# Target attention on 8 cores: where the second score piece stands, and transfers of two steps

**Profile.** One profiled execution on the slowest core, in us unless ns is written; L12 is line 12 of the kernel. 1 busy time (PEld: TensorE's weight loads), 2 busy tenths in 40 slices (PEclk: granted clock), 3 DMA queues, 4 the chain that ended last, 5 costly groups with the idle time before them and its releaser, 6 DMA issues.

```text
span 122.0 us, 3800 instructions; the slowest of 8 cores (117.2 to 122.0 us)
## 1 busy us (share of the span) xinstructions
PE 82.0 (67%) x1543; PEld 56.5 (46%) x1543; DVE 75.5 (62%) x88; ACT 44.3 (36%) x157; POOL 28.9 (24%) x88
## 2 busy tenths in 40 slices
PE   0468588308991999193687956652969982799553
PEld 0223125204880576172655844432726862687532
DVE  4508967784949943993179769900696049744820
ACT  4220089962028002900037025300281048356720
POOL 5405995050006000600041014000140006041400
PEclk9999999975699599999869999997555999999998
DMA  1989999999999999999999997999500000000000
GB/s 44 262 252 331 333 299 336 320 346 323 348 355 321 342 340 343 345 337 324 356 332 247 339 305 274 264 324 309 197 0 5 0 5 3 22 5 5 0 16 5
DMA packets 4640, 27.17 MB, mean 223 GB/s; under 512 B 528, under 2 KB 912, under 8 KB 1936
## 3 DMA queue, kind: packets, MB, share of 16 engines
q1 hardware_dynamic: 4624, 26.95, 67.7%
HBM read 26.81 MB, written 0.13 MB: 221 GB/s over the span
## 4 chain that ended last, share of the span: by engine, by line
PE 40%; DVE 18%; issue 15%; ACT 12%; DMA 7%; POOL 4%; DVEq 1%; SPq 1%; ACTq 0%; POOLq 0%
PE ps_scores L535 20%; DVE xT L290 12%; PE ps_ctx L566 11%; DMA mask_in<-mask 7%; ACT keys L444 6%; PE ps_scores L543 4%; ACT probs L408 3%; DVE negmax L294 3%; ACT weights L201 2%; PE ps_y L596 2%; POOL masked L207 1%; POOL keys L265 1%; PE ps_trans L589 1%; PE ps_ctx L573 1%; DVE probsT L304 1%
## 5 line engine op out<-in xcount | busy, mean ns | idle before, releaser
L290 DVE STREAM_TRANSPOSE xT<-x 128x2048 f32<-128x2048 f32 (+4 forms) x28 | 56.5, 2054 | 7.7 <-DMA x<-hist 7.7
L535 PE MATMUL ps_scores<-xT,keys 128*32 128x128 f32 (+4 forms) x544 | 30.4, 369 | 20.3 <-DVE xT L290 17.3
L201 POOL COPY weights<-probsT 32x104 f32<-32x104 f32 (+2 forms) x60 | 15.5, 259 | 77.7 <-DVE probsT L304 75.6
L535 PEld LDWEIGHTS ps_scores<-xT,keys 128*32 128x32 f32 x544 | 17.7, 122 | 29.6 <-issue 27.6
L566 PE MATMUL ps_ctx<-x,weights 128*32 128x128 f32 x760 | 27.9, 299 | 2.3 <-DVE weights L201 1.2
L566 PEld LDWEIGHTS ps_ctx<-x,weights 128*32 128x32 f32 x760 | 24.0, 122 | 5.4 <-issue 4.8
L408 ACT ACTIVATE probs<-ps_scores,negmax 128x416 f32<-128x416 f32 (+3 forms) x10 | 5.4, 538 | 46.9 <-DVE negmax L294 46.9
L201 ACT COPY weights<-probsT 32x104 f32<-32x104 f32 (+2 forms) x78 | 20.8, 266 | 1.9 <-DVE probsT L304 0.9
L294 DVE TENSOR_REDUCE negmax<-ps_scores 128x1 f32<-128x417 f32 (+3 forms) x10 | 5.0, 502 | 23.0 <-PE ps_scores L543 21.6
L304 DVE STREAM_TRANSPOSE probsT<-probs 128x416 f32<-128x416 f32 (+3 forms) x10 | 5.2, 520 | 7.6 <-ACT probs L408 7.4
L444 ACT COPY keys<-x 32x128 f32<-32x128 f32 (+1 forms) x20 | 7.4, 370 | 4.1 <-POOL keys L265 3.8
(11 more groups left out here) (66 smaller groups left out, 48.1 us busy)
## 6 DMA issues: line engine op xcount, KB each, us to landing
x<-hist SPq DMA_DIRECT2D x14, 1024.0 KB, 15.9
x<-hist SPq DMA_DIRECT2D x7, 1152.0 KB, 18.8
x<-hist SPq DMA_DIRECT2D x5, 512.0 KB, 9.2
x<-consts SPq DMA_DIRECT2D x1, 384.0 KB, 3.6
x<-hist SPq DMA_DIRECT2D x1, 384.0 KB, 10.2
x<-hist SPq DMA_DIRECT2D x1, 256.0 KB, 9.8
mask_in<-mask SPq DMA_DIRECT2D x1, 200.0 KB, 8.4
y<-y_out SPq DMA_DIRECT2D x1, 64.0 KB, 1.5
```

Source lines behind the costliest of these rows:

```text
L201: last = engine_copy(dst[QUAD * a:QUAD * (a + 1), t0 - base:t1 - base, tile, a, :], probsT[u % 2][QUAD * tile:QUAD * (tile + 1), t0:t1, a, :])
L290: nc.vector.transpose(xT[g % 2][:, c0:c1], x[k][:, c0:c1]).then_inc(xT_ready, 1)
L535: last = nc.tensor.matmul(ps_scores[u % 2][QUAD * tile:QUAD * (tile + 1), first:first + (full - s0) * QUAD], keys[c][:, b, n0 + tile].rear ...
```

**Old kernel.**

| what | value |
|---|---|
| time, median of 3 runs (range) | 122.47 us (121.22 to 123.31) |
| the profiled execution's own time | 123.52 us |
| its span, slowest core (all cores) | 122.0 us (117.2 to 122.0) |
| TensorE busy | 82.0 us (67%) |
| VectorE busy | 75.5 us (62%) |
| ScalarE busy | 44.3 us (36%) |
| GpSimd busy | 28.9 us (24%) |
| history read | 26.81 MB from HBM |
| one load of four steps, 1024 KB (x14) | 15.9 us from issue to landing |
| one load of two steps, 512 KB (x5, group 7) | 9.2 us |

**Reference program.**

```python
q = target_item @ W_q.T                 # (2048, 128)
k = history_sequence @ W_k.T            # history: (2048, 200, 128) float32
v = history_sequence @ W_v.T
q = q.reshape(B, 4, 32)
k = k.reshape(B, -1, 4, 32).transpose(0, 2, 1, 3)
v = v.reshape(B, -1, 4, 32).transpose(0, 2, 1, 3)
scores = jnp.einsum('bhd,bhld->bhl', q, k) / 32 ** 0.5
scores = jnp.where(mask != 0, scores, -inf)      # mask: (2048, 200), one row for all heads
attn = softmax(scores, axis=-1)
out = jnp.einsum('bhl,bhld->bhd', attn, v).reshape(B, 128)
return out @ W_o.T
```

**Modification.** The loads of groups 0 to 6 carry two steps (512 KB) each, the last one the half step too; the packing on the host follows the same table. VectorE transposes each load by itself, and the calls are ordered anew. TensorE forms both score pieces of a group ahead of both halves of the older group's products, except for group 6, where the first half of group 5's products still stands between the pieces; the projection of groups 0 to 3 follows the second piece there.

```diff
-LOADS = [[(0, 4), (4, 8), (8, T)]] * 7 + [[(0, 2), (2, 4), (4, 6), (6, 8), (8, 10), (10, 11), (11, T)]]
+LOADS = [[(0, 2), (2, 4), (4, 6), (6, 8), (8, 10), (10, T)]] * 7 + [[(0, 2), (2, 4), (4, 6), (6, 8), (8, 10), (10, 11), (11, T)]]
...
             transpose_rows(0, 0)
             nc.vector.memset(weights[0][:], 0.0).then_inc(weights_zeroed, 1)
+            transpose_rows(0, 1)
             transpose_u(0)
-            transpose_rows(0, 1)
+            transpose_rows(0, 2)
+            transpose_rows(0, 3)
             transpose_u(1)
             dve.wait_ge(uT_ready, 2)
             set_floor(1)
-            transpose_rows(0, 2)
+            transpose_rows(0, 4)
+            transpose_rows(0, 5)
             for u in range(1, WHOLE):
                 transpose_rows(u, 0)
+                transpose_rows(u, 1)
                 take_max(u - 1)
+                transpose_rows(u, 2)
                 transpose_probs(u - 1)
-                transpose_rows(u, 1)
-                transpose_rows(u, 2)
+                transpose_rows(u, 3)
+                transpose_rows(u, 4)
+                transpose_rows(u, 5)
             transpose_rows(A1, 0)
             take_max(WHOLE - 1)
+            transpose_rows(A1, 1)
             transpose_probs(WHOLE - 1)
-            transpose_rows(A1, 1)
             transpose_rows(A1, 2)
...
-            for u in range(WHOLE):
+            for u in range(WHOLE - 1):
                 scores(u, 0)
+                scores(u, 1)
                 if u >= 1:
                     weighted(u - 1, 0)
-                if u >= 2:
-                    transpose_ctx(u - 2)
-                if u == WHOLE - 1:
-                    project(0, ps_y)
-                scores(u, 1)
-                if u >= 1:
+                    if u >= 2:
+                        transpose_ctx(u - 2)
                     weighted(u - 1, 1)
+            scores(WHOLE - 1, 0)
+            weighted(WHOLE - 2, 0)
+            transpose_ctx(WHOLE - 3)
+            scores(WHOLE - 1, 1)
+            project(0, ps_y)
+            weighted(WHOLE - 2, 1)
```

**Outcome.** Change in run time: -7.7%.

| | before | after |
|---|---|---|
| time, median of 4 executions (range) | 122.56 us (121.22 to 123.31) | 112.69 us (112.23 to 113.14) |
| ratio | | 0.923, 95% interval 0.914 to 0.932 |
| spans by core in the profiled execution | 117.2 to 122.0 us | 109.5 to 110.8 us |
| TensorE busy, slowest core | 82.0 us (67%) | 76.8 us (69%) |
| VectorE busy, slowest core | 75.5 us (62%) | 78.5 us (71%) |

The kernel is 7.7% faster by this ratio (8.1% by the two medians). Some executions of any kernel run longer at a lower granted clock on some cores; the ratios leave them out, except for the last experiment, where all executions were of that kind. First the slices of the changed kernel, 2.77 us each, with the transfer share; and for comparison the transfer row of the kernel before, whose slices are 3.05 us.

The account below looks back on a forecast made before the run. The prediction took a ring of waits in the loop over groups 1 to 6 as the bound: 122.5 us, less 9.5 saved, plus 1 for transfers as a near second limit, gave 114 us, range 108 to 120.

Parts of the forecast that it names:

- the ring, not an engine, bound the loop: Loop over groups 1 to 6: a chain of waits between engines sets the time, not one engine's work.
- one sum of 2.8 us a group: Loop: products' first half and context transposition (1.52 + 0.26 us) leave, transposition falls from 2.22 to about 1.2 us.
- The 10.9 us: Loop before: each of five 12.6 us intervals, once three instruction stalls, 8.6 us in all, are left out.
- the floor of 8.8 us: VectorE per group: 6.94 us of history transpositions, plus 0.60, 0.61 and 0.12 us and six handovers.
- I take off 1 us for it: Transfers: 512 KB ones may run slower and group 6 lands near 76 us, a near second limit costing 1 us.
- 9 to 9.3: Loop after the change: expected us per interval, saving 8 to 9 us over five intervals.
- smaller transfers might run slower: History loads: transfers of 512 KB may run a little slower; part of the 1 us taken off.
- The stalls should stay: Loop: three instruction stalls like the 3.65 us one, 8.6 us in all, were expected to remain.
- The 24 us after 98.1 us hardly change: Work behind the loop, after 98.1 us in the kernel before: its 24 us expected to stay nearly the same.
- 1 to 2 were given: Start of the loop: 1 to 2 us more saved since the first loop turn starts earlier.
- The clock as the way to the other side: Granted clock falls to 1.2 GHz more often, TensorE needs about 11 us a group: 123 us; no separate chance given.

Follow-up runs that it names:

- the last experiment: The kernel before without the loads of groups 4 to 7, those groups working on history already in the buffers: 117.27 us, ratio 0.957.

**Why the prediction was right in its time, and wrong in several of its terms.**

**The main cause.** In the kernel before, the loop over groups was a ring: maximum, exponential, transposed probabilities, one history transposition of 2.22 us, first score piece, half of the older products, second score piece, next maximum. At the full clock and without a stall a turn of this order took 9.91 us, with the transfers running (in the run with 42 small products put ahead) and with their second half taken away; the transfers bring a group in about 10.0 us. That looks balanced, but the ring had no slack, so what disturbed it was added to the time. On the slowest core turns at a granted clock of 0.85 and 0.66 took 11.8 and 12.7 us (undisturbed 9.9 and, for the last turn, 10.8), and code-loading stalls cost it up to 8.6 us, 6.6 in score pieces and 2.0 in older products. Five turns took 63.2 us in place of about 50.

The change brings the engines' own turn to 8.14 us (measured without the second half of the transfers), VectorE busy throughout. Now VectorE waits for history in each of the first four turns, and a late turn can be followed by a shorter one (10.9 us, then 9.8 on the slowest core). Five turns take 51.9 us there. As a mean over the cores five turns fell from 60.3 to 53.4 us.

That the transfers are now the main limit was tested by taking away their second half: the changed kernel took 105.9 us in place of 112.7 us, and the kernel before stayed 11 us behind it, over 5 us on its least disturbed cores. They are not the only one: the last of the five turns, where TensorE keeps the old order, took 10.4 to 13.4 us with the transfers and 10.1 us without.

**That the ring, not an engine, bound the loop: right.** On the slowest cores VectorE's wait for scores in the five turns fell from 18.4 to 3.0 us, while the transfers ended near 87 and 86 us.

**Both halves counted as one sum of 2.8 us a group: they do not add.** The new order of the products alone gave a ratio of 0.924, the finer grain alone 0.917, both 0.923. At the full clock and without waits for history a turn took 9.1 us with the order alone and 8.8 us with the grain alone. So each by itself took the ring under the pace of the transfers, and beyond that there was little to win. Both together took 1.8 us off the undisturbed turn (9.91 to 8.14), not 2.8. The 10.9 us that I took as its undisturbed length held turns at the lower clock; the floor of 8.8 us that I gave VectorE was 0.7 us too high, as I had counted handovers between its instructions, and the trace shows it busy without a gap.

**"I take off 1 us for it", the transfers as a near second limit: the step that failed most.** I saw them as near and charged 1 us. They hold back the changed kernel by some 7 us (105.9 against 112.7 us; the stalls went away with them, but moved about by 42 products they had cost the changed kernel nothing that could be measured). The turns took 10.4 us on the slowest core and 10.7 us in the mean, not 9 to 9.3. The reading that would have shown it was at hand: the slowest core of the kernel before moved 319 GB/s from 35 to 85 us, and a group's 3.28 MB take 10.3 us at that rate, more than the 9 I gave the turn. I had compared landings with maxima and not paces. That smaller transfers might run slower did not come true in a way that matters: over 50 us in which they stayed full the cores moved 321 to 328 GB/s with transfers of 512 KB and 324 to 329 GB/s with those of 1024 KB.

**"The stalls should stay": wrong in what counts.** They stayed in the trace (2.2, 2.0, 1.1 and 1.5 us in the changed kernel's slowest core), but no longer added to the time. The cause that runs show is slack. With 42 small products put ahead the changed kernel got stalls of 1 to 2.2 us in score products, at an unchanged ratio (0.922), and a stall of 2.8 us in the older products stood in a turn of only 9.7 us. Their place may help as well: most of them now fall into the older group's products. That is not shown. The same 42 products in the kernel before brought a ratio of 0.976, but the stalls were also fewer and shorter in that trace, and one of 2.05 us in the older products still cost 1.7 us of its turn. That the spans of the cores now lie within 1.3 us, where they lay between 117.2 and 122.0 us, fits the slack.

**"The 24 us after 98.1 us hardly change": right in the mean, wrong for the slowest core.** Over all cores it is 24.2 and 24.5 us; on the slowest it grew from 23.9 to 27.0 us.

So the errors have opposite signs. On the slowest core they are 8.6 us of stalls that I left in, about 6 us by which the turns, paced by the transfers, came out longer (five of 10.4 in place of 9.2 us), an earlier start of 3.0 us where 1 to 2 were given, and 3.1 us more behind the loop. That 114 us came close to 112.7 us is compensation, and in part luck.

**The clock as the way to the other side: did not come.** The granted clock of the cores is 0.90 to 0.97 after and 0.88 to 0.93 before. In the last stage of the slowest core it fell to about half in the slices from 88.6 us on, and that cost time there (TensorE was busy for 19.5 us in this stage, where it was 15.3 us for about as many products before), but the loop ran at 1.00 from 32 to 83.8 us on it.

The Trainium skill, page "Runtime: NRT & Kernel Launch", section "Instruction fetch mechanics", states that code comes in blocks of 256 instructions over the sequencer's own DMA queue and that crossing a boundary is mostly hidden. The fixed places of the stalls, the same on all cores that show them and moved along by the 42 products put ahead, fit the blocks. So do their distances: from one place to the next TensorE runs 123 products or 252, each with a weight load, so about 250 or 500 instructions. That a crossing is mostly hidden agrees with the two runs in which the transfers had ended (none over 1 us after 49 us). Beside the transfers one to six of them a core took over 1 us, up to about 4 us (3.97 us in one run), and here the measurement decides. The Trainium skill, page "DMA: Bandwidth & Descriptors", section "Queues, rings and completion order", states that a DMA engine takes turns between its queues packet by packet; that would make a code block wait behind history packets. The stalls' end with the transfers fits it, but no run here separates this from other ways of contention.

**What to carry to other kernels.**

Compare paces before adding up savings: bytes of a stage over the measured rate, the busy time of its busiest engine, and the length of its ring. Once the ring is shorter than the first two, cutting it further brings little, and two cures of the same ring don't add: here each alone brought a ratio of 0.92, and so did both. A ring whose length equals the pace of the transfers (9.91 us against 10.0 us here) is not balanced: it has no slack, and clock dips and code-loading stalls are added to the time nearly in full. A ring of 8 to 9 us took them up. A cheap way to that slack was to put the older group's products behind the work that closes the ring.

**What the runs showed of the hardware that I had not expected.**

- Code-loading stalls sit at fixed instructions. 42 products more at the start moved them by 42 products on all cores where they show: one stood 14 products before the end of an older group's products (52 of them), and then 5 before the end of the score piece ahead of these. Not every core shows each of them: one of 1 to 4 us on one core can be under 1 us on its neighbour.
- They come with the transfers. With the history transfers in flight to about 87 us they show up to 84 us (before) and 88 us (after), of 1.1 to 3.8 us, a few of the last of them starting within 3 us after the last large landing; with the transfers ended near 45 us none over 1 us came after 49 us, in either order.
- History transfers of 512 KB and of 1024 KB, queued ahead, ran at the same rate: 324 and 329 GB/s over 50 us on core 0.
